# A software pipeline of 36 bodies on five engines: a loop of two bodies, or all bodies written out

## The diff under test

`run_bodies` no longer opens a loop. All 36 bodies, -2 to 34, are emitted one behind another, on each of the five engines, with constants for the body number, the semaphore counts and the addresses.

```diff
-FIRST_BODY, LOOP_FROM, LOOP_TO, LAST_BODY = -2, 3, 29, PAIRS + 2
+FIRST_BODY, LAST_BODY = -2, PAIRS + 2
...
-def run_bodies(eng, engine, body):
+def run_bodies(engine, body):
 
     before = [0, 0]
-    add = lambda n, times: [b + x * times for b, x in zip(before, n)]
-    for i in range(FIRST_BODY, LOOP_FROM):
+    for i in range(FIRST_BODY, LAST_BODY + 1):
         body(Turn.fixed(i), pieces(engine, i), use_number(i, before))
-        before = add(bank_uses(i), 1)
-    steady = bank_uses(LOOP_FROM)
-    with eng.Fori(0, (LOOP_TO - LOOP_FROM) // 2) as r:
-        for q in range(2):
-            start = Turn.fixed(LOOP_FROM + q)
-            so_far = [x + 2 * n * r for x, n in zip(add(steady, q), steady)]
-            body(Turn(start.v + 2 * r, start.p, start.h + r), pieces(engine, LOOP_FROM), use_number(LOOP_FROM, so_far))
-    before = add(steady, LOOP_TO - LOOP_FROM)
-    for i in range(LOOP_TO, LAST_BODY + 1):
-        body(Turn.fixed(i), pieces(engine, i), use_number(i, before))
-        before = add(bank_uses(i), 1)
+        before = [b + n for b, n in zip(before, bank_uses(i))]
...
-            run_bodies(sp, "sp", body)
+            run_bodies("sp", body)
```

More of the change, by code:

```diff
@@ L508, in body @@
                             nc.gpsimd.tensor_tensor(y, y, b.state[n % 4][:], ALU.add).then_inc(y_added, 1)
-            run_bodies(pool, "pool", body)
+            run_bodies("pool", body)
         @block.scalar
@@ L643, in _ @@
             nc.scalar.preload_act_table_set(EXP_SET)
-            run_bodies(act, "act", body)
+            run_bodies("act", body)
         @block.vector
@@ L755, in body @@
                         nc.vector.tensor_tensor(b.inter[:, k], b.ag[:], gu_ps, ALU.mult).then_inc(inter_ready, 1)
-            run_bodies(dve, "dve", body)
+            run_bodies("dve", body)
         @block.tensor
@@ L871, in body @@
                         up(b.ws_u, t, k).then_inc(u_full, 1)
-            run_bodies(pe, "pe", body)
+            run_bodies("pe", body)
 RING = 4
```

## The program it belongs to

```python
h = _L0_tok_ref(x, ln_w, ln_b, W, b, pos_emd)              # layernorm of 768 values, 768 -> 192
h = jnp.concatenate([h, txt], axis=1)                      # 64 x 324 x 192
h = h + _L0_attn_ref(_layernorm(h), A_log, W_bc, b_bc, W_1, b_1, W_d, b_d)
h = h + _L0_ffn_ref(_layernorm(h), Wg, e_bias, W_gate_up, W_down, Wsg, Wsu, Wsd)

# _L0_attn_ref: 16 states per channel, a scan over the 324 rows
deltaA = jnp.exp(jnp.einsum('bld,dn->bldn', delta, A))
deltaB_u = jnp.einsum('bld,bln,bld->bldn', delta, Bm, x)
h = dA_i * h + dBu_i                                       # step over l
y = jnp.einsum('bdn,bn->bd', h, c_i)

# _L0_ffn_ref: a shared expert on all rows, and 6 of 128 experts per row, 192 rows each
shared = jax.nn.silu(x @ Wsg) * (x @ Wsu) @ Wsd
return routed + shared
```

## Where the time went without the edit

| | before |
|---|---|
| median of 3 runs, us | 4214.24 (4213.37 to 4216.73) |
| profiled execution, us | 4215.05 |
| its span, us | 4213.1 |
| TensorE busy (matmul) | 3809.9 us, 90% |
| VectorE busy | 3271.8 us, 78% |
| GpSimd busy | 3019.3 us, 72% |
| ScalarE busy | 2639.2 us, 63% |

### Its profile

The page is one execution under the profiler, slowest core; times in us unless marked ns, Lnnn a source line. Parts: engine busy times, 40 slices in busy tenths (PEclk is TensorE's granted clock), DMA queues, the critical chain, the costliest instruction groups (busy, mean ns, idle before and its releaser), DMA issues. The chain is left out here.

```text
span 4213.1 us, 74856 instructions
## 1 busy us (share of the span) xinstructions
PE 3809.9 (90%) x22114; PEld 2893.5 (69%) x22114; DVE 3271.8 (78%) x5523; ACT 2639.2 (63%) x4838; POOL 3019.3 (72%) x1609
## 2 busy tenths in 40 slices
PE   3469999999999999999999999998887999999998
PEld 2346666766666666666666666666556999999997
DVE  1788888888888888888888888888614777777774
ACT  1468888778888777888878788877641222222222
POOL 0887888887888888788788788888503666666665
PEclk8669999999999999999999999999998999999999
DMA  3333333333333333333333332332106888888886
GB/s 84 89 82 85 84 92 97 82 94 99 85 85 90 92 92 88 94 85 91 97 80 94 92 93 79 93 83 77 48 13 155 209 208 208 207 209 208 208 208 140
DMA packets 245582, 473.55 MB, mean 112 GB/s; under 512 B 41693, under 2 KB 164129, under 8 KB 245269
## 3 DMA queue, kind: packets, MB, share of 16 engines
q1 hardware_dynamic: 205840, 429.90, 38.0%
q0 software_dynamic: 36864, 37.98, 5.9%
q10 hardware_dynamic: 2564, 1.82, 0.2%
HBM read 404.99 MB, written 64.56 MB: 111 GB/s over the span
## 5 line engine op out<-in xcount | busy, mean ns | idle before, releaser
L508 POOL TENSOR_TENSOR y<-y,state 128x972 f32<-128x972 f32 x448 | 1015.0, 2266 | 340.2 <-DVE state L669 331.0
L487 POOL TENSOR_TENSOR state<-du,b_rows 128x972 f32<-128x972 f32 x512 | 1189.1, 2336 | 3.0
L663 DVE TENSOR_TENSOR_SCAN ps<-ps,state 128x972 f32<-128x972 f32 x512 | 1113.6, 2181 | 61.6 <-ACT ps L531 48.1
L531 ACT ACTIVATE ps<-delta,a_neg 128x324 f32<-128x324 f32 x1536 | 727.2, 521 | 320.2 <-DVE state L669 259.7
L669 DVE TENSOR_TENSOR state<-ps,c_rows 128x972 f32<-128x972 f32 x512 | 597.9, 1168 | 35.2 <-DVE ps L663 0.5
L1043 POOL DMA_INDIRECT out_rows<-yo,scatter_idx x256 | 369.5, 1443 | 298.0 <-DVE scatter_idx L1126 239.6
L783 PE MATMUL ps<-ws_d,inter 116*98 116x192 f32 (+1 forms) x3072 | 536.2, 328 | 17.7 <-issue 13.4
L783 PEld LDWEIGHTS ps<-ws_d,inter 116*98 116x98 f32 (+1 forms) x3072 | 498.4, 174 | 25.7 <-issue 18.8
L755 DVE TENSOR_TENSOR inter<-ag,ps 116x648 f32<-116x648 f32 x256 | 211.5, 826 | 314.2 <-PE ps L768 314.1
L765 PE MATMUL ps<-x2f,ws_u 128*116 128x324 f32 x1024 | 341.2, 456 | 51.3 <-ACT ag L639 49.3
L765 PE MATMUL ps<-x2f,ws_g 128*116 128x324 f32 x1024 | 335.8, 451 | 28.0 <-DVE inter L755 22.4
(11 more groups left out here) (174 smaller groups left out, 7339.0 us busy)
## 6 DMA issues: line engine op xcount, KB each, us to landing
b_rows<-bc_rows SPq DMA_DIRECT2D x256, 324.0 KB, 5.0
c_rows<-bc_rows SPq DMA_DIRECT2D x256, 324.0 KB, 5.6
w_lo<-in_we_up SPq DMA_DIRECT2D x128, 348.0 KB
w_down<-in_we_down SPq DMA_DIRECT2D x128, 336.0 KB
x_in<-in_x SPq DMA_DIRECT2D x32, 1176.0 KB, 7.9
w_hi<-in_we_up SPq DMA_DIRECT2D x256, 116.0 KB
image_cnt<-running_counts SPq DMA_DIRECT2D x256, 81.0 KB
w_lo<-in_we_up SPq DMA_DIRECT2D x128, 116.0 KB
```

The costliest lines, as they stand in the source:

```text
L487: nc.gpsimd.tensor_tensor(b.state[n % 4][:], b.du[t.p][:], row, ALU.mult).then_inc(input_ready, 1)
L508: nc.gpsimd.tensor_tensor(y, y, b.state[n % 4][:], ALU.add).then_inc(y_added, 1)
L531: ins = nc.scalar.activation(to[:, c * L:c * L + L], b.delta[t.p][:, c, :], ACT.Exp, scale=b.a_neg[:, c, k:k + 1])
L663: nc.vector.tensor_tensor_scan(s, s, b.state[k % 4][:].rearrange("p a t -> p (a t)"), 0.0, ALU.mult, ALU.add).then_inc(scan_done, 1)
```

## On the chip

About level: a run takes 0.17% less time than it did.

| | before | after |
|---|---|---|
| median of 20 runs, us | 4213.40 (4208.94 to 4220.86) | 4207.26 (4203.58 to 4209.07) |
| span of the profiled execution, us | 4213.1 | 4206.5 |
| VectorE busy, us | 3271.8 | 3292.8 |
| GpSimd busy, us | 3019.3 | 3015.7 |

By the medians that is 6.1 us less, 0.15%. The ratio of the runs is 0.9983 with a 95% interval of 0.9977 to 0.9990, which is clear of 1. The change lies within 0.2%, to which the prediction gave a chance of 0.37; it gave 0.48 to more than that.

A forecast was written before the change was run, and what follows sets the result against it. A ring of waits among ScalarE, VectorE, GpSimd and TensorE was taken to set each body; 7 us from the bodies and 2 to 3 us from the loop's ends turn 4214 into about 4205 us, range 4185 to 4222, 8 in 10.

The forecast's parts named there:

- GpSimd's sum starts just ahead of the choice: In written-out bodies, whose GpSimd waits compare with constants, VectorE's choice comes just behind GpSimd's sum and takes 3.02 us.
- the choice behind the jump, 2.96 us: VectorE's first operation after the loop's jump back, taken as long as in the written-out body, 3.02 us; mid-pair 0.95 us.
- VectorE's idle time at the jump lies on the ring: VectorE's 2.28 us on "issue" before the choice delays its next scan, in the circle of waits that sets a body.
- 0.54 us less for two bodies, 13 times: Loop bodies: two cost 182.98 us before and 182.44 us after the change; 13 times the difference gives 7 us.
- 2 to 3 us at the loop's ends: Estimated further gain from no longer entering and leaving the loop.
- the pair of bodies that was taken as typical: Two loop bodies, 89.26 and 93.72 us between GpSimd's memsets, 182.98 us together, the longer containing the jump back.
- The period of 91.22 us: Time from 2838.72 to 2929.94 in the old kernel, beside its written-out body, taken as every body's new period.
- A body of 89.3 us throughout, 4156 us: Faster case: VectorE first in every body, 26 x (91.49 - 89.26) = 58 us gone, 4156 us.
- A body of 92.2 us from other collisions or a long instruction stream fetched late, 4232 us: Strongest slower case: a body costs 0.7 us more than the loop's mean, 26 bodies make 4232 us; slower had 0.15.

## Afterwards

### Why the prediction was right

The time was put at 4205 us (4185 to 4222) and came out at 4207.26 us; the kernel before went down from 4213.40, by 6.1 us (ratio 0.9983, 0.9977 to 0.9990).

**The main cause.** Writing out the bodies takes the loop's jump from VectorE and gives back nearly the same time as a collision of VectorE with GpSimd, in which the engine that starts second is held until the first is nearly through. Before, VectorE sat idle for 2.1 to 2.3 us at each of 12 jumps, 26.6 us in all. After, its first operation of a body, the choice of experts, takes 3.0 us instead of 0.95 in the bodies where it had gone first: 87.1 us for 32 of them instead of 62.7. In a pair of bodies the loop paid one jump (2.4 us) and one collision (2.1 us), 4.5 us over two bodies of 89.26 us; the written-out kernel pays two collisions, 3.8 us over them (91.12 + 91.18 us). That it was the order of the two engines was shown by forcing it: all bodies written out, and the GpSimd sum that starts next to the choice made to wait for it, took 4158.92 us, 1.24% below the kernel before (ratio 0.9876, 0.9860 to 0.9893), with the choice back at 0.95 us. With the same wait in the loop kernel it was 4194.08 us. At equal order the loop therefore costs 35 us; of that the change as made kept 6.

**Why the order turned.** Said ahead: in the written-out bodies GpSimd's sum starts just ahead of the choice, because its waits compare with constants. That held in all 28 bodies from the old loop's start on. GpSimd clears one column with a memset once per body, and the sum follows it. In the middle of the old loop's pair and in most written-out bodies the choice starts 0.16 us after that memset; the sum starts 0.19 us after it where the counts of its waits come from the loop's register, and 0.11 us where they are constants. With GpSimd alone left in the loop the kernel took 4169.05 us (ratio 0.9909): the last of five engines to be written out costs some 31 us by the ratios, (0.9983 - 0.9909) x 4213. The prediction took the choice behind the jump, 2.96 us, for the same meeting. There, in the rows shown, the sum was over when the choice came 2.5 us after the memset, and GpSimd's next operation, the first product of the next pair, held it. The price was alike, so the sum did not suffer.

**Whose jump it was.** Said ahead: VectorE's idle time at the jump lies on the ring, the circle of waits between the engines that sets the length of a body. With VectorE alone written out the kernel took 4170.06 us (ratio 0.9913, 0.9896 to 0.9929), and most bodies behind the other engines' jumps took 89.3 to 89.5 us, their neighbours 89.2. TensorE still sat idle for 1.1 us at such a jump; hardly any of it reached the ring.

**The sum.** Said: 0.54 us less for two bodies, 13 times, is 7 us, and 2 to 3 us at the loop's ends. Measured between the memsets of bodies 2 and 28: 2377.8 us before, 2372.5 after, 5.3 us or 0.41 us for two; the rest of the span gave 1.3 us. Both terms were too large, so 9 us were forecast and 6 came. The trace shows 12 jumps on VectorE, where 13 were said; the 13 pairs of the sum are right. In the pair of bodies that was taken as typical TensorE was on time; in the written-out kernel it is late by half a microsecond in five of 26 bodies, in the loop in three, each time behind a stretch in which its clock was granted at half (the last section). The period of 91.22 us, taken from one written-out body of the old kernel, was the right measure, though it rested on that body alone: the new bodies take 91.10 to 91.25 us where TensorE is on time and, but for one of 91.37 us, 91.55 to 91.69 us where it is late.

**The sides that did not come.** A body of 89.3 us throughout, 4156 us, needs the choice first; it is what the added wait or a GpSimd in the loop comes close to. A body of 92.2 us from other collisions or a long instruction stream fetched late, 4232 us, did not come: VectorE's idle time ahead of the 32 choices adds up to 0.0 us. The instruction queues even moved less: 157 and 157 packets before, 126 and 111 after.

The Trainium skill ("Runtime: NRT & Kernel Launch", the section "Instruction fetch mechanics") says that a taken branch to a target outside the window that has been fetched stalls the engine, and that straight code is fetched ahead. The 2.2 us of "issue" at VectorE's jumps and none in the straight code agree with that; that the wait is a fetch, no row shows.

### What to carry to other kernels

A change that only removes overhead also moves the moments at which engines meet. Where two of them hold each other up and start within a tenth of a microsecond of each other, find out which one is on the critical ring and fix the order with a wait, before such a change is judged: here the wait turned 0.15% into 1.2%. To forecast a loop that is written out, look for a body of the same work that is already written out, and compare its period with the loop's, body by body, not with the best body of the loop.

### What was not expected of the hardware

Six of the 28 bodies of the changed kernel that were timed are half a microsecond longer than usual, 91.55 to 91.69 us. There TensorE's matmuls take longer in the middle of its work; here is TensorE's timeline of the changed kernel, first in a usual body, then in one of these, the same matmuls:

```profile
2359.02 1.35 PE L754 MATMUL ps<-x2f,ws_u 128*116 128x324 f32 x4
2360.30 0.81 PE L757 MATMUL ps<-x2f,ws_u 64*116 64x324 f32 x4
...
2450.20 2.43 PE L754 MATMUL ps<-x2f,ws_u 128*116 128x324 f32 x4
2452.56 1.36 PE L757 MATMUL ps<-x2f,ws_u 64*116 64x324 f32 x4
```

The same two stretches by engine (busy time and instructions of TensorE, its weight loads, VectorE, ScalarE and GpSimd, then the granted clock of TensorE, the DMA share and GB/s):

```profile
2359.00:2361.00 2.00, 2.00 (x9) 0.92 (x8) 1.86 (x2) 1.99 (x5) 1.89 (x1) 1.00 0.74 160
2450.90:2453.50 2.60, 2.60 (x8) 1.00 (x6) 1.17 (x1) 2.60 (x7) 2.44 (x2) 0.50 0.34 74
```

The granted clock is 0.50 there, the lower of TensorE's two levels (1.2 GHz), and 1.00 (2.4 GHz) in the usual body. TensorE loses 1.6 us (2.43 + 1.36 against 1.35 + 0.81), of which 0.5 us reach the body's end, and the next choice comes 0.62 us after the memset. Such a stretch lies some 16 us ahead of each of the seven late choices of the changed kernel, of which the first follows body 1. It also lies ahead of the choices that came late and lost in the two kernels with one engine apart: at 0.50 from 2064.5 to 2066.5 us with GpSimd alone in the loop, and from 2505.2 to 2507.5 us with VectorE alone written out. In the loop kernel three of six such stretches between bodies 3 and 28 fall early in a body and delay no choice. Why the clock falls just there stays open: in the 3 us ahead of it (2447 to 2450) TensorE was busy for 2.30 us, and in the usual body (2355.8 to 2358.8) for 2.30 us as well.

Nor was it expected that a GpSimd instruction whose wait counts come from the loop's register starts only 0.08 us later than one with constants, and that so little decides over 2.1 us in every body. Whether the computing of the counts or the comparing takes these 0.08 us was not told apart.
